# Scatter steps of few columns one by one between the main steps, and a later wait for half of g's copies, in a two-product graph kernel

## The chip, the cores and the metric

The kernel runs on one core of one Trainium2 chip. The metric is the time of one execution on the device in microseconds (us); lower is better.

## What is computed

A graph layer on 5120 nodes with 64 features. `adj` is a dense 5120 x 5120 float32 matrix (105 MB); it is used twice, once transposed and once as it is.

```python
h0 = maximum(layernorm(x), 0)
u = par_u[0] * par_u[1] * (diag_u[:, None] * h0[:2048] @ W_u) + h0[:2048]
i = par_i[0] * par_i[1] * (diag_i[:, None] * h0[2048:] @ W_i) + h0[2048:]
e = concatenate([u, i])
h = adj @ (adj.T @ e)                       # 5120 x 64
out = x + (h - mean(h)) * rsqrt(var(h) + 1e-5) * gamma + beta + h0
```

## The kernel before

`adj` is read once, in ten panels of 512 columns (`panels` = 10, k = 0 to 9). A panel is held in `nat[:, k % 2]` as 40 tiles of 128 rows, so two panels fit at a time. SyncE loads it in ten groups of four tiles (L170), 1 MB each.

For each panel TensorE does two products. The first, `gather(k, g)` (L434), gives g = adj_panel.T @ e, 64 values for each of the panel's 512 columns: 80 matmuls of 256 columns into the PSUM tile `acc1[k % 2]`. VectorE then turns g (`turn_g`, L339), and ScalarE spreads it with 16 copies (`spread_g`, L257, each raises `g_ok` by one) into `g_rep`: the first eight fill slots 0 to 7, the other eight slots 8 to 15. Meanwhile VectorE transposes the panel's tiles in place in blocks of 32 x 32 (`turn`, L333, ten times 128 x 2048; each raises `turned`); seven of a panel's ten stand ahead of `turn_g`, three behind it.

The second product adds adj_panel @ g to h, whose transpose stays in PSUM over all panels. It takes blocks of 32 rows by 64 columns of weights (`g_rep`), four row groups q by two column halves c. Of the 40 tiles, 32 are "main": `main_block` (L442) streams 512 columns, and a main step s of eight blocks is slot s of `g_rep`; there are 16 steps. The other eight tiles are "lo": `lo_block` (L448) streams 256 columns; a lo step r uses slots 2r and 2r + 1, so there are 8 steps of eight blocks. A float32 matmul shows as two matmul records and two weight loads. `h_main[q]` are banks 0 to 3, `h_lo[q]` parts of banks 4 to 7.

TensorE's order is written out by hand at the end of its program. For k = 1 to 8: all eight lo steps (`scatter_lo(k)`), main steps 0 to 7, `gather(k + 1)`, main steps 8 to 15. Panel 0 does its 16 main steps and then its lo steps. In the last panel 12 main steps follow the lo steps, then the first matmuls of the closing layer norm (L513), which need the lo part copied out (`hlo_ok`, four copies of ScalarE released by `lo_done`), then the remaining main steps.

The waits: `scatter_lo(k)` waits for two of the panel's transposes, for all 16 copies and for the cleared `acc1` (`acc_zero`). Main step 0 waits for all ten transposes and the first eight copies, main step 8 for all copies. `lo_done` and `p2_done` tell SyncE which part of the buffer it may load over, in this order in its queue: for panel k the first two groups once `lo_done` has reached k - 1, the other eight once `p2_done` has. `spread_g(k)` waits for `p2_done` of panel k - 2.

Of the kernel before, what the change touches and what calls it, by code (L numbers as in the profile page):

```python
# [13 lines left out]
QUADS = P // Q  # L14
SUB = 4
W = 512
BLOCKS = W // Q
OCT = BLOCKS // 2
WH = W // 2
GROUP = SUB  # L20
LO = 8
MAIN = 16
LO_STEPS = BLOCKS // 2
SPLIT = OCT
# [5 lines left out]
def gnn_kernel(nc, x, adj, w_u, diag_u, par_u, w_i, diag_i, par_i, gamma, beta, out):  # L30
# [5 lines left out]
    groups = tiles // GROUP  # L36
# [4 lines left out]
    last = panels - 1  # L41
# [5 lines left out]
    with ctx:  # L47
# [3 lines left out]
        def sem(name):  # L51
            return ctx.enter_context(nc.semaphore(name))
# [81 lines left out]
        g_ok = sem("g_ok")  # L134
        turned = sem("turned")
        acc_zero = sem("acc_zero")
        lo_done = sem("lo_done")
# [14 lines left out]
        G_COPIES = 16  # L152
# [7 lines left out]
        @block.sync  # L160
        def _(sp):
            def x_load(g):
                a, b = pre_at[g], pre_at[g + 1]
                sp.dma_start(x_sb[:, a:b, :].rearrange("p (s u) c -> p s u c", u=SUB),
                             x_v[:, a // SUB:b // SUB]).then_inc(x_in[g], 16)

            def load(k, g):
                src = adj[GROUP * P * g:GROUP * P * (g + 1), W * k:W * (k + 1)]
                dst = nat[:, k % 2, GROUP * g:GROUP * (g + 1), :]
                sp.dma_start(dst, src.rearrange("(p u) j -> p u j", u=SUB)).then_inc(loaded[k % 2][g], 16)  # L170

            x_load(0)
            for g in range(groups):
                load(0, g)
                if g + 1 < n_pre:
                    x_load(g + 1)
            for g in range(groups):
                load(1, g)
            for k in range(2, panels):
                sp.wait_ge(lo_done, k - 1)  # L180
                for g in range(groups):
                    if GROUP * g == LO:
                        sp.wait_ge(p2_done, k - 1)
                    load(k, g)
            for i, t in enumerate(OUT_TILES):
                sp.wait_ge(o_ok, i + 1)
                sp.dma_start(out_v[:, t // SUB:(t + LO) // SUB],
                             o_sb[:, i].rearrange("p (s u) c -> p s u c", u=SUB)).then_inc(stored, 16)
            sp.wait_ge(stored, 16 * len(OUT_TILES))
# [215 lines left out]
        @block.tensor  # L405
        def _(pe):
            def pre_transpose(g):
                pe.wait_ge(h_ok, g + 1)
                if g >= 1:
                    pe.wait_ge(hT1_ok, g)  # L410
                for t in range(PRE_GROUPS[g]):
                    i = nc.tensor.transpose(hT1_bank(t), h_sb[:, g % 2, t, :], ident[:])  # L412
                i.then_inc(hT1_done, 1)

            def pre_weights(g):
                if g == 0:
                    pe.wait_ge(user_in, 16 * 2)
                if pre_at[g] == user_tiles:
                    pe.wait_ge(item_in, 16 * 2)
                if g >= 1:  # L420
                    pe.wait_ge(e_ok, g)
                pe.wait_ge(hT1_ok, g + 1)
                w = wts[:, 0 if pre_at[g] < user_tiles else 1, :]
                for t in range(PRE_GROUPS[g]):
                    i = nc.tensor.matmul(e_ps[:, t, :], hT1[:, t, :], w, start=True, stop=True)  # L425
                i.then_inc(hw_done, 1)

            def gather(k, g):
                pe.wait_ge(loaded[k % 2][g], 16 * (k // 2 + 1))
                if k >= 2 and g == 0:  # L430
                    pe.wait_ge(acc_zero, k - 1)
                for t in range(GROUP * g, GROUP * (g + 1)):
                    for c in range(2):
                        i = nc.tensor.matmul(acc1[k % 2][half(c), :], e_sb[:, t, :],  # L434
                                             nat[:, k % 2, t, WH * c:WH * (c + 1)],
                                             start=(k < 2 and t == 0), stop=(t == tiles - 1),
                                             skip_group_check=True)
                i.then_inc(p1_done, 1)

            def main_block(k, q, c, i):  # L440
                a = nat[quad(q), k % 2, LO + MAIN * c:LO + MAIN * (c + 1), quad(i)]
                return nc.tensor.matmul(h_main[q][half(c), :], g_rep[quad(q), k % 2, i, :], a,  # L442
                                        start=(k == 0 and i == 0), stop=(k == last and i == BLOCKS - 1),
                                        tile_position=(Q * q, HALF * c))

            def lo_block(k, q, c, i):
                a = nat[quad(q), k % 2, 0:LO, quad(i)]
                return nc.tensor.matmul(h_lo[q][half(c), :], g_rep[quad(q), k % 2, i, :], a,  # L448
                                        start=(k == 0 and i < 2), stop=(k == last and i >= BLOCKS - 2),
                                        tile_position=(Q * q, HALF * c), skip_group_check=True)  # L450

            def scatter_lo(k):
                pe.wait_ge(turned, groups * k + LO // GROUP)
                pe.wait_ge(g_ok, G_COPIES * (k + 1))

                pe.wait_ge(acc_zero, max(k + 1, 2))
                for r in range(LO_STEPS):
                    for c in range(2):
                        for q in range(QUADS):
                            i = lo_block(k, q, c, 2 * r + c)  # L460
                i.then_inc(lo_done, 1)

            def scatter(k, slots):
                if slots[0] == 0:
                    pe.wait_ge(turned, groups * (k + 1))
                    pe.wait_ge(g_ok, G_COPIES * k + G_COPIES // 2)
                if slots[-1] >= OCT:
                    pe.wait_ge(g_ok, G_COPIES * (k + 1))
                for s in slots:
                    for c in range(2):  # L470
                        for q in range(QUADS):
                            i = main_block(k, q, c, s)
                if slots[-1] == BLOCKS - 1:
                    i.then_inc(p2_done, 1)

            pe.wait_ge(ident_ok, 1)
            pre_transpose(0)
            pre_weights(0)
            for g in range(n_pre):
                pe.wait_ge(e_ok, g + 1)  # L480
                first, end = pre_at[g] // GROUP, pre_at[g + 1] // GROUP
                gather(0, first)
                if g == 0:
                    pre_transpose(1)
                if g + 1 < n_pre:
                    pre_weights(g + 1)
                for a in range(first + 1, end):
                    gather(0, a)
                if g + 2 < n_pre:
                    pre_transpose(g + 2)  # L490
            for g in range(groups):
                gather(1, g)
            scatter(0, range(OCT))
            scatter(0, range(OCT, BLOCKS))
            scatter_lo(0)
            for k in range(1, last):
                scatter_lo(k)
                scatter(k, range(SPLIT))
                for g in range(groups):
                    gather(k + 1, g)  # L500
                scatter(k, range(SPLIT, BLOCKS))

            def rows_of(i, t):
                c = (OUT_TILES[i] - LO) // MAIN
                return nc.tensor.matmul(d_ps[i][:, t, :], hT[half(c), (OUT_TILES[i] - LO) % MAIN + t, :, :],  # L505
                                        cen2[half(c), :], start=True, stop=True)

            scatter_lo(last)
            scatter(last, range(12))
            pe.wait_ge(cen2_ok, 1)  # L510
            pe.wait_ge(hlo_ok, QUADS)
            for t in range(LO):
                i = nc.tensor.matmul(d_ps[0][:, t, :], hT_lo[:, t, :, :], cen2[:], start=True, stop=True)  # L513
            i.then_inc(d_done, 1)
            scatter(last, range(12, BLOCKS))
            pe.wait_ge(hA_ok, 2)
            pe.wait_ge(hV_ok, 2)
            pe.wait_ge(g_ok, G_COPIES * panels)
            for i in range(1, len(OUT_TILES), 2):
                for t in range(LO):  # L520
                    a = rows_of(i, t)
                    b = rows_of(i + 1, t)
                a.then_inc(d_done, 1)
                b.then_inc(d_done, 1)
# [22 lines left out]
```

## Time and profile before

| | us |
|---|---|
| time, median of 3 runs | 425.72 (425.12 to 427.82) |
| the profiled execution: its own time | 427.21 |
| its span | 425.4 |
| TensorE matmuls busy | 386.0 (91%) |
| VectorE busy | 270.5 (64%) |
| ScalarE busy | 79.7 (19%) |
| chain that ended last: gather L434, main L442, lo L448 | 36%, 32%, 8% |

The chain that ended last runs back from the last instruction to what released each step. "issue" in it, and as a releaser elsewhere, is time for which the profile names nobody. PE are matmuls, PEld weight loads, DVE VectorE, ACT ScalarE, SPq the queue of SyncE. Matmuls are pipelined and overlap, so their number times their mean is more than the time they take.

### The profile page before, as it was taken

What the parts mean: (1) busy time and instruction counts of PE and PEld (TensorE: products, weight loads), DVE (VectorE), ACT (ScalarE), POOL (GpSimd) and SP (SyncE); (2) the same over time, 40 slices, a digit from 0 to 9 for tenths busy, and PEclk for the clock granted to TensorE, in tenths of its full rate; (3) what the DMA queues carried; (4) which work ended last, traced back from release to release, by engine and by line L of the source; (5) the groups of instructions that cost most, each with busy time, mean ns of one, the idle gap of its engine ahead of it and who ended that gap; (6) DMA issues with size and microseconds to landing.
All of it is one profiled execution on the core that took longest, in us unless ns stands there. A gap on an engine that the chain in (4) does not pass through costs nothing.

```text
span 425.4 us, 12001 instructions
## 1 busy us (share of the span) xinstructions
PE 386.0 (91%) x5640; PEld 230.9 (54%) x5640; DVE 270.5 (64%) x265; ACT 79.7 (19%) x194; POOL 18.5 (4%) x27
## 2 busy tenths in 40 slices
PE   2768999999879999999999999999999999999950
PEld 2445766474435564565556556466555654655550
DVE  2789999911945298089249619907934970991266
ACT  2112141500014006003200600500230060042030
POOL 4324200000000000000000000000000000000000
PEclk9896999999999999999999999999999999999965
DMA  7999990019993993996699299489759929900012
GB/s 208 366 381 387 388 374 8 3 47 393 387 361 124 389 385 105 379 386 222 229 387 366 64 392 386 163 319 387 285 189 388 387 60 392 367 7 3 2 51 74
DMA packets 57201, 108.37 MB, mean 255 GB/s; under 512 B 3360, under 2 KB 5920, under 8 KB 57152
## 3 DMA queue, kind: packets, MB, share of 16 engines
q1 hardware_dynamic: 55552, 107.49, 69.4%
q8 instruction: 44, 0.72, 0.7%
q10 hardware_dynamic: 1472, 0.05, 0.2%
q0 software_dynamic: 128, 0.07, 0.2%
q14 instruction: 5, 0.04, 0.0%
HBM read 106.29 MB, written 1.31 MB: 253 GB/s over the span
## 4 chain that ended last, share of the span: by engine, by line
PE 78%; DVE 10%; SPq 4%; DMA 4%; issue 2%; ACT 2%; DVEq 0%; ACTq 0%
PE bank L434 36%; PE bank L442 32%; PE bank L448 8%; SPq L170 4%; DMA nat<-in_adj 3%; DVE nat L333 2%; PE bank L425 1%; DVE e_sb L328 1%; DVE st L302 1%; DVE e_sb L326 1%; DVE h_sb L309 1%; DVE nat L390 1%; DVE nat L385 1%; DVE nat L395 1%; DVE mv L305 1%
## 5 line engine op out<-in xcount | busy, mean ns | idle before, releaser
L333 DVE STREAM_TRANSPOSE nat<-nat 128x2048 f32<-128x2048 f32 x100 | 221.8, 2276 | 109.4 <-PE bank L434 109.4
L434 PE MATMUL bank<-nat,e_sb 128*64 128x256 f32 x1600 | 183.2, 389 | 7.7 <-DMA nat<-in_adj 4.4
L434 PEld LDWEIGHTS bank<-nat,e_sb 128*64 128x64 f32 x1600 | 115.2, 140 | 76.3 <-issue 10.7
L442 PE MATMUL bank<-nat,g_rep 32*64 32x512 f32 x2560 | 144.6, 589 | 1.0 <-issue 1.0
L257 ACT COPY g_rep<-g_turn 32x256 f32<-32x256 f32 x160 | 64.4, 402 | 271.2 <-DVE g_turn L339 267.6
L442 PEld LDWEIGHTS bank<-nat,g_rep 32*64 32x64 f32 x2560 | 61.6, 132 | 72.8 <-issue 71.5
L448 PE MATMUL bank<-nat,g_rep 32*64 32x256 f32 x1280 | 36.8, 376 | 3.1 <-issue 3.1
L448 PEld LDWEIGHTS bank<-nat,g_rep 32*64 32x64 f32 x1280 | 32.1, 131 | 11.5 <-issue 10.4
L412 PE MATMUL bank<-ident,h_sb 128*64 128x128 f32 x40 | 6.6, 306 | 11.1 <-DVE h_sb L316 11.1
L381 DVE TENSOR_REDUCE ssq<-nat 128x8 f32<-128x512 f32 x5 | 3.4, 681 | 19.8 <-ACT nat L270 19.8
L425 PEld LDWEIGHTS bank<-wts,hT 64*128 64x128 f32 x80 | 10.2, 201 | 4.4 <-issue 4.4
L425 PE MATMUL bank<-wts,hT 64*128 64x64 f32 x80 | 11.2, 290 | 1.5 <-ACT hT L234 1.5
L412 PEld LDWEIGHTS bank<-ident,h_sb 128*64 128x64 f32 x40 | 4.2, 120 | 12.7 <-issue 8.1
L339 DVE STREAM_TRANSPOSE g_turn<-bank 128x256 f32<-128x256 f32 x10 | 4.4, 442 | 6.2 <-PE bank L434 5.8
L234 ACT COPY hT<-bank 64x512 f32<-64x512 f32 x10 | 5.5, 579 | 15.1 <-PE bank L412 15.1
L215 POOL TENSOR_TENSOR x_sb<-x_sb,bet 128x256 f32<-128x256 f32 (+1 forms) x7 | 7.9, 1128 | 4.7 <-DMA bet<-in_L_gnn_ln_beta 4.2
L211 POOL TENSOR_TENSOR x_sb<-x_sb,h_sb 128x256 f32<-128x256 f32 (+1 forms) x7 | 6.7, 960 | 24.8 <-DVE h_sb L316 24.8
L505 PE MATMUL bank<-cen,nat 64*128 64x64 f32 x64 | 5.9, 366 | 1.8 <-ACT nat L281 1.8
L302 DVE BATCH_NORM_STATS2 st<-x_sb 128x6 f32<-128x64 f32 x40 | 5.6, 205 | 3.0 <-DMA x_sb<-in_x 3.0
L505 PEld LDWEIGHTS bank<-cen,nat 64*128 64x128 f32 x64 | 5.8, 277 | 2.6 <-ACT nat L281 2.6
L228 ACT ACTIVATE sd<-mv,eps 128x4 f32<-128x4 f32 (+1 forms) x7 | 2.1, 299 | 20.8 <-DVE h_sb L309 20.7
L270 ACT ACTIVATE nat<-bank 128x512 f32<-128x512 f32 x5 | 2.9, 592 | 15.8 <-PE bank L513 11.0
(34 smaller groups left out, 51.1 us busy)
## 6 DMA issues: line engine op xcount, KB each, us to landing
nat<-in_adj SPq DMA_DIRECT2D x100, 1024.0 KB, 14.2
result<-nat SPq DMA_DIRECT2D x5, 256.0 KB, 2.1
x_sb<-in_x SPq DMA_DIRECT2D x3, 256.0 KB, 11.7
x_sb<-in_x SPq DMA_DIRECT2D x4, 128.0 KB, 9.4
gam<-in_L_gnn_ln_gamma POOLq DMA_DIRECT2D x1, 32.0 KB, 6.4
bet<-in_L_gnn_ln_beta POOLq DMA_DIRECT2D x1, 32.0 KB, 8.0
coef<-in_L_gnn_diag_u ACTq DMA_DIRECT2D x1, 8.0 KB, 2.3
wts<-in_L_gnn_W_u ACTq DMA_DIRECT2D x1, 16.0 KB, 4.0
```

What stands on the lines that cost most here:

```text
L170: sp.dma_start(dst, src.rearrange("(p u) j -> p u j", u=SUB)).then_inc(loaded[k % 2][g], 16)
L211: nc.gpsimd.tensor_tensor(rows, rows, h_sb[:, g % 2, 0:size, :], ALU.add).then_inc(y_step, 1)
L215: nc.gpsimd.tensor_tensor(rows, rows, bet[:].unsqueeze(1).broadcast_to([P, size, d]), ALU.add).then_inc(y_step, 1)
L257: nc.scalar.copy(g_rep[quad(q), k % 2, OCT * c:OCT * (c + 1), Q * a:Q * (a + 1)], g_turn[quad(2 * c + a), :].rearrange("p (s i) -> p s i", ...
L302: step(nc.vector.bn_stats(st1[:, t, :], rows[:, t, :]))
L333: nc.vector.transpose(a, a).then_inc(turned, 1)
L412: i = nc.tensor.transpose(hT1_bank(t), h_sb[:, g % 2, t, :], ident[:])
L425: i = nc.tensor.matmul(e_ps[:, t, :], hT1[:, t, :], w, start=True, stop=True)
L434: i = nc.tensor.matmul(acc1[k % 2][half(c), :], e_sb[:, t, :], nat[:, k % 2, t, WH * c:WH * (c + 1)], start=(k < 2 and t == 0), stop=(t == ...
L442: return nc.tensor.matmul(h_main[q][half(c), :], g_rep[quad(q), k % 2, i, :], a, start=(k == 0 and i == 0), stop=(k == last and i == BLOCK ...
L448: return nc.tensor.matmul(h_lo[q][half(c), :], g_rep[quad(q), k % 2, i, :], a, start=(k == 0 and i < 2), stop=(k == last and i >= BLOCKS - 2),
L505: return nc.tensor.matmul(d_ps[i][:, t, :], hT[half(c), (OUT_TILES[i] - LO) % MAIN + t, :, :], cen2[half(c), :], start=True, stop=True)
```

## The change

`scatter_lo` is cut into `lo_step(k, r)` and `scatter` into `main_step(k, s)`. The order becomes, for k = 1 to 9: lo 0, lo 1, main 0, lo 2, main 1, lo 3, and so on to main 5, lo 7, then main 6, main 7. In panel 0 each of the main steps 8 to 15 is followed by a lo step. Lo steps 0 to 3 wait only for the first eight copies of g; the wait for all 16 stands ahead of lo step 4. The number of matmuls is the same.

```diff
@@ -449,29 +449,41 @@
                                         start=(k == 0 and i < 2), stop=(k == last and i >= BLOCKS - 2),
                                         tile_position=(Q * q, HALF * c), skip_group_check=True)
 
-            def scatter_lo(k):
-                pe.wait_ge(turned, groups * k + LO // GROUP)
-                pe.wait_ge(g_ok, G_COPIES * (k + 1))
-
-                pe.wait_ge(acc_zero, max(k + 1, 2))
-                for r in range(LO_STEPS):
-                    for c in range(2):
-                        for q in range(QUADS):
-                            i = lo_block(k, q, c, 2 * r + c)
-                i.then_inc(lo_done, 1)
-
-            def scatter(k, slots):
-                if slots[0] == 0:
+            def lo_step(k, r):
+                if r == 0:
+                    pe.wait_ge(turned, groups * k + LO // GROUP)
+                    pe.wait_ge(g_ok, G_COPIES * k + G_COPIES // 2)
+
+                    pe.wait_ge(acc_zero, max(k + 1, 2))
+                if 2 * r == OCT:
+                    pe.wait_ge(g_ok, G_COPIES * (k + 1))
+                for c in range(2):
+                    for q in range(QUADS):
+                        i = lo_block(k, q, c, 2 * r + c)
+                if r == LO_STEPS - 1:
+                    i.then_inc(lo_done, 1)
+
+            def main_step(k, s):
+                if s == 0:
                     pe.wait_ge(turned, groups * (k + 1))
                     pe.wait_ge(g_ok, G_COPIES * k + G_COPIES // 2)
-                if slots[-1] >= OCT:
+                if s == OCT:
                     pe.wait_ge(g_ok, G_COPIES * (k + 1))
-                for s in slots:
-                    for c in range(2):
-                        for q in range(QUADS):
-                            i = main_block(k, q, c, s)
-                if slots[-1] == BLOCKS - 1:
+                for c in range(2):
+                    for q in range(QUADS):
+                        i = main_block(k, q, c, s)
+                if s == BLOCKS - 1:
                     i.then_inc(p2_done, 1)
+
+            def scatter_first(k):
+
+                lo_step(k, 0)
+                lo_step(k, 1)
+                for s in range(LO_STEPS - 2):
+                    main_step(k, s)
+                    lo_step(k, s + 2)
+                for s in range(LO_STEPS - 2, SPLIT):
+                    main_step(k, s)
 
             pe.wait_ge(ident_ok, 1)
             pre_transpose(0)
@@ -490,29 +502,33 @@
                     pre_transpose(g + 2)
             for g in range(groups):
                 gather(1, g)
-            scatter(0, range(OCT))
-            scatter(0, range(OCT, BLOCKS))
-            scatter_lo(0)
+            for s in range(OCT):
+                main_step(0, s)
+            for s in range(OCT, BLOCKS):
+                main_step(0, s)
+                lo_step(0, s - OCT)
             for k in range(1, last):
-                scatter_lo(k)
-                scatter(k, range(SPLIT))
+                scatter_first(k)
                 for g in range(groups):
                     gather(k + 1, g)
-                scatter(k, range(SPLIT, BLOCKS))
+                for s in range(SPLIT, BLOCKS):
+                    main_step(k, s)
 
             def rows_of(i, t):
                 c = (OUT_TILES[i] - LO) // MAIN
                 return nc.tensor.matmul(d_ps[i][:, t, :], hT[half(c), (OUT_TILES[i] - LO) % MAIN + t, :, :],
                                         cen2[half(c), :], start=True, stop=True)
 
-            scatter_lo(last)
-            scatter(last, range(12))
+            scatter_first(last)
+            for s in range(SPLIT, 12):
+                main_step(last, s)
             pe.wait_ge(cen2_ok, 1)
             pe.wait_ge(hlo_ok, QUADS)
             for t in range(LO):
                 i = nc.tensor.matmul(d_ps[0][:, t, :], hT_lo[:, t, :, :], cen2[:], start=True, stop=True)
             i.then_inc(d_done, 1)
-            scatter(last, range(12, BLOCKS))
+            for s in range(12, BLOCKS):
+                main_step(last, s)
             pe.wait_ge(hA_ok, 2)
             pe.wait_ge(hV_ok, 2)
             pe.wait_ge(g_ok, G_COPIES * panels)
```

## Rows read from the trace of the kernel before

**Rows 1.** The page's span, busy shares with counts, and the instructions' DMA queue

```profile
span 425.4 us, 12001 instructions
PE 386.0 (91%) x5640; PEld 230.9 (54%) x5640; DVE 270.5 (64%) x265; ACT 79.7 (19%) x194; POOL 18.5 (4%) x27
...
q8 instruction: 44, 0.72, 0.7%
```

**Rows 2.** Chain in order of time, core 0: start us, us, what

```profile
92.52 0.54 SPq L170
...
132.90 0.38 issue
...
137.00 6.87 PE bank L442 x128
...
384.57 0.39 issue
```

**Rows 3.** Timeline of 110 to 210: start, us, engine, line, operation, count, idle before

```profile
125.78 7.12 PE L442 MATMUL bank<-nat,g_rep 32*64 32x512 f32 x128
...
126.38 6.80 ACT L257 COPY g_rep<-g_turn 32x256 f32<-32x256 f32 x16 [40.29 <-DVE g_turn L339]
...
126.66 6.66 DVE L333 STREAM_TRANSPOSE nat<-nat 128x2048 f32<-128x2048 f32 x3
...
133.25 3.29 PEld L448 LDWEIGHTS bank<-nat,g_rep 32*64 32x64 f32 x128 [1.23 <-issue]
133.28 3.71 PE L448 MATMUL bank<-nat,g_rep 32*64 32x256 f32 x128 [0.38 <-issue]
...
136.76 7.11 PE L442 MATMUL bank<-nat,g_rep 32*64 32x512 f32 x128
```

**Rows 4.** Timeline of panels 0 and 1, TensorE matmuls

```profile
74.97 13.99 PE L442 MATMUL bank<-nat,g_rep 32*64 32x512 f32 x256
88.76 7.11 PE L448 MATMUL bank<-nat,g_rep 32*64 32x256 f32 x256
95.66 7.07 PE L442 MATMUL bank<-nat,g_rep 32*64 32x512 f32 x128
```

**Rows 5.** Chain in order of time: L442 behind L448 in panels 3, 4, 7, 8

```profile
172.43 7.58 PE bank L442 x128
...
208.58 3.40 PE bank L442 x54
...
212.03 4.53 PE bank L442 x74
...
315.99 7.46 PE bank L442 x128
...
352.02 2.57 PE bank L442 x48
...
355.55 4.55 PE bank L442 x80
```

**Rows 6.** DMA queues of 209.5 to 210.6, then of 242.4 to 243.6: packets, MB, share

```profile
q1 hardware_dynamic: 212, 0.42, 99.9%
q8 instruction: 1, 0.02, 5.8%
...
q8 instruction: 1, 0.02, 5.6%
```

**Rows 7.** Timeline, weight loads: panel 3, then panel 4

```profile
168.69 3.29 PEld L448 LDWEIGHTS bank<-nat,g_rep 32*64 32x64 f32 x128 [1.24 <-issue]
...
177.21 0.32 PEld L442 LDWEIGHTS bank<-nat,g_rep 32*64 32x64 f32 x16 [0.54 <-issue]
...
204.84 3.29 PEld L448 LDWEIGHTS bank<-nat,g_rep 32*64 32x64 f32 x128 [1.24 <-issue]
...
212.03 0.23 PEld L442 LDWEIGHTS bank<-nat,g_rep 32*64 32x64 f32 x15 [0.93 <-issue]
```

**Rows 8.** Who waited for whom, in total: us, times, longest

```profile
PEld bank L434 <- DMA nat<-in_adj: 7.1, 6, 1.2
```

## The prediction

> **What bounds the kernel now.** I read the page's busy shares first: the matrix engine is busy 386.0 of 425.4 us [rows 1], so what can be won is a gap between its matmuls, or the order in which they stream. Then the chain in order of time, to see which gaps lie on the path [rows 2]. From 125.8 us on it is almost all TensorE: the second half of the 512-column product (L442, from 125.78 [rows 3]), 0.38 us of "issue", the 256-column steps (L448), then L442 again. The 0.38 us comes back before each of the eight `scatter_lo(k)`, k = 2 to 9; first and last stand there. "Issue" only says that the profile names no releaser, so I looked at the timeline around it [rows 3]: the weight loads of L448 start at 133.25, after 1.23 us of idleness, and the sixteenth copy of g (L257) ends at 126.38 + 6.80 = 133.18. This is the wait `g_ok >= 16(k+1)` of `scatter_lo`. The engine is held by the last of ScalarE's copies.
>
> Before 125 us another thing sets the time. `load(2)` can start only when `scatter_lo(0)` is done (SP issues at 92.52 [rows 2]), and `gather(2)` waits six times for its data, the only waits of this kind [rows 8]. What panels 0 and 1 save on TensorE after 92.5 us is lost in that wait.
>
> **The gap.** What would the 512-column steps take if nothing held their successor? In panel 0 sixteen of them run straight into L448 without a wait: 74.97 to 88.76 is 13.79 us, 6.90 for eight, and the 128 records of L448 follow at once [rows 4]. So after 125.78 the next steps could start at 132.68; they start at 133.28. That is 0.60 us per panel, more than the 0.38 that the chain shows, because a matmul's tail overlaps its successor (88.96 against 88.76). Started cold, L448 takes 133.28 to 136.76 = 3.48 us to the next start [rows 3]; in an unbroken stream two phases take 88.76 to 95.66 = 6.90, one 3.45 [rows 4]. Cold start: 0.03.
>
> Steps `lo_step(k, 0..3)` read slots below 8, so they need the first eight copies: 126.38 + 8 x 0.425 = 129.8 us, three us early. The wait on all sixteen moves to step 4, which comes after two 512-column steps or more; they are there at 133.18. Its cover is over 3 us. Gain: 8 x (0.60 + 0.03) = 5.0 us.
>
> **The wait that comes closer.** `main_step(k, 0)` waits for all ten transposes of the panel; behind that wait stands everything else on TensorE. Before, 3.5 us of L448 covered it; now two lo steps, 2 x 3.45 / 8 = 0.86. The last transpose ends at 126.66 + 6.66 = 133.32 [rows 3]. From the end of a releaser to the first matmul is 0.10 (133.18 to 133.28), so the step can start at 133.42, and it is due at 132.68 + 0.86 = 133.54. It fits, by 0.12 us. The weights are not loaded ahead, so I charge a cold start, 0.03 to 0.1 per panel; I take 0.05: 8 x 0.05 = 0.4 us lost. Bounds: 0, and 0.3 per panel (2.4) if the whole first round of loads were late.
>
> **Alternating.** Streaming is the limit in both kinds of step: the rows of panel 0 show a passage from 512 to 256 columns and one back at no cost beyond the steps themselves (13.79 = 16 x 0.862; 6.90 = 16 x 0.431) [rows 4]. I cost the new switches at 0. In panel 0 the sum of steps is the same, so `lo_done` comes at the same time and `load(2)` starts as before: 0.
>
> **Moved behind it.** SP: `lo_done(k)` comes some 5 us later (six 512-column steps, 6 x 0.86, stand ahead of the last lo step). It frees two of ten loads of the panel after next, which is gathered a panel later, tens of us away; SP's queue waits for `p2_done` just behind, and that comes earlier. 0. ScalarE: `lo_done` of the last panel releases four copies (`hlo_ok`), at 6.80 / 16 = 0.43 each 1.7 us; the matmuls that want them stand six 512-column steps behind the last lo step, 5.2 us. 0, with 3.5 us of cover. Reads of `g_rep` end long before `spread_g(k+2)`. 0.
>
> **Instruction blocks.** The stretch of L442 behind L448 is not equally long in all panels. It is 6.87 us in panel 2 [rows 2], but 7.58 and 7.46 in panels 3 and 7, 7.98 (3.40 + 0.05 + 4.53) in panel 4 and 8.08 (2.57 + 0.96 + 4.55) in panel 8 [rows 5]; a break 54 and 48 records deep in the latter two. Surplus: 0.71 + 0.59 + 1.11 + 1.21 = 3.6 us. The page tells why: queue 8 brings 44 packets of instructions, 0.72 MB, for 11280 weight loads and matmuls [rows 1], that is 256 instructions each. By the code a panel has 80 + 128 + 64 matmuls, each of them two matmul records and two weight loads (64 lo blocks show as x128 [rows 3]): 1088 instructions or 4.25 packets, so a boundary moves by 64 per panel and returns after four: panels 3 and 7, 4 and 8. In the stretch 209.5 to 210.6 such a packet is on the DMA engines, which `load` (queue 1) fills to 99.9% [rows 6]; weight loads go on at 212.03 after 0.93 us without any [rows 7].
>
> I assume that a packet is asked for when the sequencer enters the one before, 256 instructions earlier. In panel 4 the break is at instruction 256 + 2 x 54 = 364, so it was asked for near 108. Loads and matmuls of L448 issue at 3.29 us per 256 [rows 7]: 204.84 + 108 x 0.0129 = 206.2, and it was there at 212.0: 5.8 us. In panel 3 the break is one quarter block later (428), asked for at 168.69 + 172 x 0.0129 = 170.9, there at 177.21: 6.3 us. In panel 5 (boundary near 300, asked for at 242) the packet passes at 242.4 to 243.6, ahead of the queue of loads [rows 6], and there is no break: some 3 us.
>
> Now the new order. From the third lo step on, 64 instructions take 0.86 + 0.43 = 1.29 us, so any 256 take 5.2. The sequencer also runs ahead of the array by what its queue holds. The idle times at the gap show it: loads pause 1.23 us, matmuls 0.38, a lead of 0.85. Before, this lead was gone at the start of L448, since the sequencer itself was held; now it is mostly kept. So 5.2 + 0.85 = 6.0 us from asking to need, against 5.8 to 6.3. Surplus after: panels 3 and 7 about 0.3 each, 4 and 8 about 0.1 each, and panels 2 and 6 (boundary near 490; before, 6.5 us of cover and no break, now about 6.1) 0.2 each: 1.2 us. Bounds: 0 where requests slip ahead of the loads as in panel 5; without any lead, 2 x 1.1 + 2 x 0.6 + 2 x 1.0 = 5.4. I take the low value, since both reasons for it have rows. Gain 3.6 - 1.2 = 2.4 us, from +3.6 to -1.8.
>
> The Trainium skill (Runtime: NRT & Kernel Launch, "Instruction fetch mechanics") says that instructions come in 16 KiB blocks of 256 and that crossing into one is mostly hidden. By that the whole term would be 0 and the sum 4.6 us of gain; the block size agrees with the trace (0.72 MB / 44), the hiding does not in four of the panels (0.93 us in panel 4).
>
> **Sum.** -5.0 + 0.4 - 2.4 = -7.0 us. On the profiled execution: span 425.4 to 418.4, its own time 427.2 to 420.2. The median of the runs, 425.7, lies 1.5 below that execution; 425.7 - 7.0 = 418.7 us.
>
> **Rivals.**
> (a) The order of steps leaves the instruction breaks as they are: only the gap is won, 5.0 - 0.4 = 4.6: 421.1. For it: a packet's delay is set by `load` traffic, which is not touched. Against: the cover in panels 4 and 8 grows from 4.8 (147 x 0.0129 + 108 x 0.0268) to 6.0. The rule of the Trainium skill quoted above gives this time too.
> (b) The breaks grow. Without the lead the new order has 5.2 us of cover everywhere, less than the 5.8 of panels 3 and 7 and the 6.5 of panels 2 and 6 before: 1.8 lost, 425.7 - 4.6 + 1.8 = 422.9.
> (c) The transposes take the place of the copies: 0.3 per panel at `main_step(k, 0)` in place of 0.05, 2.0 more: 420.7. With 0.12 us of room this is near.
> (d) The change doesn't do what it says: the gap belongs to the passage from 512 to 256 columns, not to the copies. Then only the blocks gain: 423.3. Panel 0 speaks against it: same passage, no gap.
> (e) Slower: each switch between kinds waits for the tail of the one before, which is 0.20 us (88.96 - 88.76). Panels 1 to 9 have 12 more switches each, panel 0 has 14: 122 x 0.20 = 24.4, 443 us. It decides from 7.0 / 122 = 57 ns on. Against: both passages in panel 0 cost nothing measurable.
>
> **Chances.** Forecast 0.57 (its own range 417 to 420.4), (a) 0.15, (b) 0.10, (c) 0.08, (d) 0.04, (e) 0.06. About 1% (4.3 us) is what a measurement of this kernel can tell from no change, so the border of faster is 421.4. Faster: forecast, (c), two thirds of (a): 0.75. Slower: (e) 0.06, rounded to 0.05 with its mild forms. Same: 0.20. The range 416.8 (all breaks gone, no cold start: 425.7 - 5.0 - 3.6 is 417.1, and a little of scatter) to 422.0 holds the forecast, (a) and (c), 0.80.
>
> **What would show it.** L448 following L442 without "issue" in the chain, and its groups of 16 records between those of L442: the gap. Idle weight loads just before `main_step(k, 0)`: (c). First halves (L442 and L448 together) of equal length, 10.3 us, in all panels: the blocks; over 11 us in panels 2, 3, 6, 7: (b). Start-to-start of a pair of steps above 1.29 us: (e). The forecast is wrong if the lead of the sequencer is lost at the wait for the transposes, or if a switch costs.

## The result, and the profile after

| | before | changed |
|---|---|---|
| median, same comparison, 14 executions each | 427.70 us | 422.69 us |
| ratio, 95% interval | | 0.988 (0.9858 to 0.9902) |
| profiled execution: own time, span | 427.21, 425.4 | 422.58, 420.8 |

The change makes the kernel 5.0 us faster (427.7 x 0.0098 to 0.0142: 4.2 to 6.1). Forecast was 7.0 less, to 418.7, in a range that ended at 422.0; 422.69 lies outside it, 4.0 us above the forecast. Half of that is the base: the median of three that the forecast started from, 425.72, was 2.0 us low. The same kernel before has 427.7 here and 427.8 to 429.1 in the later comparisons. The other half is the gain, 5.0 in place of 7.0.

The profile of the changed kernel, its page:

```profile
span 420.8 us, 12001 instructions
PE 385.0 (91%) x5640; PEld 224.7 (53%) x5640; DVE 270.6 (64%) x265; ACT 79.7 (19%) x194; POOL 18.1 (4%) x27
```

Its chain in order of time, panel 2 and the second half of panel 1, which answers to [rows 2]; then panels 3 and 7, and the end:

```profile
127.52 7.05 PE bank L442 x128
134.57 0.86 PE bank L448 x32
135.43 0.86 PE bank L442 x16
136.29 0.43 PE bank L448 x16
136.72 0.86 PE bank L442 x16
...
143.17 1.85 PE bank L442 x32
145.03 17.42 PE bank L434 x160
...
178.31 0.45 PE bank L448 x4
...
318.55 0.47 issue
...
396.36 3.70 PE bank L442 x64
```

"Issue" before L448 is gone in all eight panels. The last row is the end of the second product: from the start of the second half of panel 1 to there, the kernel before took 404.60 - 125.85 = 278.8 us, this one 400.06 - 127.52 = 272.5. That is 6.2 us less. But the stretch begins 1.67 us later (127.52 against 125.85), and this comes from the very start: the first 512-column step stands at 76.93 in place of 74.97 [rows 4]. Nothing ahead of it was changed. Of the gain, 4.6 us reach the span.

The timeline around the first lo steps, which answers to [rows 3]:

```profile
127.45 7.12 PE L442 MATMUL bank<-nat,g_rep 32*64 32x512 f32 x128
...
128.05 6.81 ACT L257 COPY g_rep<-g_turn 32x256 f32<-32x256 f32 x16 [40.01 <-DVE g_turn L339]
...
128.32 6.66 DVE L333 STREAM_TRANSPOSE nat<-nat 128x2048 f32<-128x2048 f32 x3
134.37 1.07 PE L448 MATMUL bank<-nat,g_rep 32*64 32x256 f32 x32
...
135.23 1.06 PE L442 MATMUL bank<-nat,g_rep 32*64 32x512 f32 x16
136.09 0.64 PE L448 MATMUL bank<-nat,g_rep 32*64 32x256 f32 x16
...
136.52 1.06 PE L442 MATMUL bank<-nat,g_rep 32*64 32x512 f32 x16
```

L448 starts 6.92 us after L442 (134.37 - 127.45), not 7.50, and half a microsecond before the last copy of g ends at 134.86. Main step 0 starts at 135.23, 0.25 after the last transpose (128.32 + 6.66 = 134.98), 0.86 after lo step 0: no wait. A pair of steps takes 136.52 - 135.23 = 1.29 us. A whole panel without a break is 34.79 us long (two starts of `gather` apart), where it was 35.43.

What is left of the breaks shows at 178.31 in panel 3 (0.9 us, by the starts of `gather`) and at 318.55 in panel 7 (1.1 us). And there is a row with no counterpart before, in `gather(5)`:

```profile
231.09 1.49 PEld L434 LDWEIGHTS bank<-nat,e_sb 128*64 128x64 f32 x16 [0.39 <-DMA nat<-in_adj]
```

The last group of the panel's data comes late, by 0.15 us for the matmuls. The waits for data are now nine, not six [rows 8]:

```profile
PEld bank L434 <- DMA nat<-in_adj: 7.6, 9, 1.2
```

### The profile page after: what moved, and what is told of

The parts are those of the page before. It is cut to its first block, busy times and chain, and to the rows that moved or that the text cites. A ratio compares the mean times of both kernels' runs of the same rounds, so it can differ in the third digit from the quotient of the medians.

```text
span 420.8 us, 12001 instructions
## 1 busy us (share of the span) xinstructions
PE 385.0 (91%) x5640; PEld 224.7 (53%) x5640; DVE 270.6 (64%) x265; ACT 79.7 (19%) x194; POOL 18.1 (4%) x27
## 4 chain that ended last, share of the span: by engine, by line
PE 80%; DVE 9%; SPq 4%; DMA 4%; ACT 2%; issue 1%; DVEq 0%; ACTq 0%
PE bank L434 37%; PE bank L442 32%; PE bank L448 8%; SPq L170 4%; DMA nat<-in_adj 3%; PE bank L425 2%; DVE nat L333 2%; DVE e_sb L328 1%; DVE st L302 1%; DVE e_sb L326 1%; DVE nat L390 1%; DVE nat L385 1%; DVE nat L395 1%; DVE h_sb L309 1%; DVE ssq L381 1%
## 5 line engine op out<-in xcount | busy, mean ns | idle before, releaser
L434 PE MATMUL bank<-nat,e_sb 128*64 128x256 f32 x1600 | 183.0, 388 | 7.9 <-DMA nat<-in_adj 4.1
L442 PE MATMUL bank<-nat,g_rep 32*64 32x512 f32 x2560 | 155.5, 589 | 0.0
L434 PEld LDWEIGHTS bank<-nat,e_sb 128*64 128x64 f32 x1600 | 114.6, 139 | 76.5 <-issue 9.9
L442 PEld LDWEIGHTS bank<-nat,g_rep 32*64 32x64 f32 x2560 | 57.8, 131 | 47.8 <-issue 43.0
L448 PE MATMUL bank<-nat,g_rep 32*64 32x256 f32 x1280 | 50.1, 374 | 0.7 <-issue 0.7
L448 PEld LDWEIGHTS bank<-nat,g_rep 32*64 32x64 f32 x1280 | 29.1, 132 | 37.3 <-issue 36.7
L412 PE MATMUL bank<-ident,h_sb 128*64 128x128 f32 x40 | 7.8, 348 | 10.6 <-DVE h_sb L316 10.6
L425 PEld LDWEIGHTS bank<-wts,hT 64*128 64x128 f32 x80 | 11.3, 219 | 4.9 <-issue 4.9
L425 PE MATMUL bank<-wts,hT 64*128 64x64 f32 x80 | 12.3, 309 | 1.5 <-ACT hT L234 1.5
L328 DVE TENSOR_TENSOR e_sb<-e_sb,h_sb 128x256 f32<-128x256 f32 (+1 forms) x7 | 5.7, 807 | 0.2
```

The lines of the kernel that those rows point to most:

```text
L328: nc.vector.tensor_tensor(e, e, h_sb[:, g % 2, 0:size, :], ALU.add).then_inc(e_ok, 1)
```

## Experiments

Two theories to begin with. **A**: ScalarE's copies held TensorE (0.64 us per panel, 5.1 in all), and the rest of the change is what instruction blocks make of it. **B**: the alternation brings the gain, since 256-column steps in a row or the passage to them cost something.

A "break" is the time by which the first half of a panel (its lo steps and main steps 0 to 7) is longer than in a panel where nothing interrupts it. For each version I give the ratio to the kernel before in the same comparison, and from its trace three lengths: the stretch from the start of the second half of panel 1 to the end of the second product, the sum of the breaks of panels 2 to 8, and the waits for data in `gather` of panels 3 to 9. All are sums over the panels' starts of L448, L442 and L434.

| version | time, us | ratio (95%) | stretch | breaks | data |
|---|---|---|---|---|---|
| before (two traces) | 427.7 to 429.1 | 1 | 278.8, 279.1 | 3.6, 4.0 | 0, 0 |
| changed (four traces) | 422.7, 422.6, 421.7, 421.6 | 0.9880, 0.9838, 0.9841, 0.9854 | 272.5, 272.4, 271.1, 273.5 | 2.4, 2.1, 1.1, 2.5 | 0.2, 0.3, 0.1, 1.1 |
| split wait alone (three) | 420.6, 420.7, 420.6 | 0.9824, 0.9794, 0.9833 | 272.3, 271.3, 270.7 | 0.8, 0.7, 0.3 | 1.6, 0.7, 0.4 |
| order alone | 425.6 | 0.9938 (0.9916 to 0.9961) | 276.9 | 1.8 | 0 |
| thin loads, before | 423.9 | 0.9899 (0.9876 to 0.9922) | 275.1 | 0 | 0 |
| thin loads, changed | 419.1 | 0.976 (0.9727 to 0.9793) | 270.0 | 0 | 0 |

### The wait without the order

```diff
 def scatter_lo(k):
     pe.wait_ge(turned, groups * k + LO // GROUP)
-    pe.wait_ge(g_ok, G_COPIES * (k + 1))
+    pe.wait_ge(g_ok, G_COPIES * k + G_COPIES // 2)
     pe.wait_ge(acc_zero, max(k + 1, 2))
     for r in range(LO_STEPS):
+        if 2 * r == OCT:
+            pe.wait_ge(g_ok, G_COPIES * (k + 1))
```

> The order of the kernel before (all eight lo steps, then main steps); only the wait is split: lo steps 0 to 3 wait for eight copies, lo step 4 for all. Theory (the copies hold TensorE, 0.60 to 0.64 us per panel): the eight pauses before L448 are gone, 4.8 to 5.1 us less than before; the breaks at instruction blocks, 3.6 us in the trace of before, shrink by up to 1.5 us since the sequencer keeps its lead; together 5 to 6.5 us less, so the whole gain of the change comes without any alternation. Rival (the pause belongs to the passage from 512 to 256 columns): within 1 us of before.

Measured: 420.62 us against 428.17, ratio 0.9824 (0.9797 to 0.9852), 7.5 us less, more than the 5 to 6.5 expected: the breaks shrink by about 3 us, not by 1.5. The whole gain of the change comes from the wait without any alternation; B is out as the account of it. The chain of a later trace of this version, panels 1 to 3:

```profile
126.68 7.05 PE bank L442 x128
133.73 3.45 PE bank L448 x128
137.18 6.87 PE bank L442 x128
144.05 17.42 PE bank L434 x160
...
168.52 3.45 PE bank L448 x128
171.97 6.91 PE bank L442 x128
```

No "issue", L448 in 3.45 us, and in panel 3 hardly a break: 6.91 where 7.58 stood [rows 5].

### The order without the wait

```diff
 def lo_step(k, r):
     if r == 0:
         pe.wait_ge(turned, groups * k + LO // GROUP)
-        pe.wait_ge(g_ok, G_COPIES * k + G_COPIES // 2)
+        pe.wait_ge(g_ok, G_COPIES * (k + 1))
         pe.wait_ge(acc_zero, max(k + 1, 2))
-    if 2 * r == OCT:
-        pe.wait_ge(g_ok, G_COPIES * (k + 1))
```

> The alternating order of the changed kernel, but lo step 0 waits for all 16 copies, as before the change. Theory: the eight pauses of 0.6 us stay, time within 1.5 us of before, and the rest of the difference is what the blocks of instructions do. Rival (the alternation brings the gain): 4 to 6 us less than before, as the changed kernel.

Measured: 425.63 against 428.17, 2.5 us less. That is between the two expectations. Its chain shows why:

```profile
126.02 7.05 PE bank L442 x128
133.07 0.38 issue
133.46 1.12 PE bank L448 x32
134.58 0.86 PE bank L442 x16
```

The pause stands as before. What this version gains are the breaks, 1.8 us in place of 3.6 to 4.0. So, by this one trace, the order has an effect of its own, on the blocks, where TensorE is held at lo step 0.

### Are the breaks made by load traffic?

Both kernels with the loads of panels 3 to 9 cut to 16 of 512 columns; all else stays, so the second product works on stale numbers.

```diff
 def load(k, g):
-    src = adj[GROUP * P * g:GROUP * P * (g + 1), W * k:W * (k + 1)]
-    dst = nat[:, k % 2, GROUP * g:GROUP * (g + 1), :]
+    w = W if k < 3 else 16
+    src = adj[GROUP * P * g:GROUP * P * (g + 1), W * k:W * k + w]
+    dst = nat[:, k % 2, GROUP * g:GROUP * (g + 1), 0:w]
```

> The kernel before, but the loads of panels 3 to 9 bring 16 of 512 columns, so the output is not the reference's; every instruction of the other engines and every wait stays. Theory (instruction packets are late because load traffic stands ahead of them): the breaks in panels 3, 4, 7 and 8 vanish, all panel periods are 35.43 us, 3.6 us less than before. Rival (the breaks have another cause, such as crossing the block itself): they stay, less than 1 us gained.

> The changed kernel with loads of 16 columns for panels 3 to 9 (output not the reference's), once more, since the first profile of it was disturbed. Theory: all panel periods 34.79 us, 5.1 us less than the kernel before with the same thin loads (423.85 against 428.17 of before), so about 9.4 us less than before. Rival (a price per switch that the breaks hid): periods above 34.9 us.

Measured: 423.85 and 419.14 us. In the first all panels take 35.43 or 35.44 us, in the second all 34.79. The chain of the first (its L443, L449 and L435 are L442, L448 and L434) in panel 3, where 7.58 stood:

```profile
169.80 3.71 PE bank L449 x128
173.51 6.87 PE bank L443 x128
180.38 17.42 PE bank L435 x160
```

The breaks are gone with the traffic, and the pause of 0.39 us stays. The stretch of the kernel before shrinks by 3.7 to 4.0 us, as large as the breaks. Between the two thin versions there is nothing but the pause: 275.1 - 270.0 = 5.1 us, 8 x 0.64, and 4.7 us between the medians, 6.0 by the two ratios (they are from two comparisons). The alternation has no price per switch. (A first run of the second kernel was disturbed, with single executions of 470 and 1639 us and a median of 421.9, and is left out.)

### Do they sit at block boundaries?

```diff
-            pe.wait_ge(ident_ok, 1)
+            for _ in range(128):
+                pe.wait_ge(ident_ok, 1)
             pre_transpose(0)
```

The 128 waits become 64 instructions, 63 more than before, at a place where TensorE has nothing to do.

> The kernel before with 63 more semaphore instructions at the start of TensorE's program, where it waits for data anyway; nothing else. Theory (the breaks come where a block of 256 instructions ends and the next is late): every boundary lies 63 instructions earlier in its panel, so breaks of 0.6 to 1.2 us stand in panels 2, 3, 6 and 7, and none in 4 and 8. Rival (something in panels 3, 4, 7 and 8 themselves, or in the time): they stay in 3, 4, 7 and 8.

Measured: breaks of 0.75, 1.19, 0.80, 1.26 and 1.14 us in panels 2, 3, 6, 7 and 8. Its chain:

```profile
137.75 3.71 PE bank L448 x128
141.47 7.62 PE bank L442 x128
...
177.65 3.40 PE bank L442 x56
181.06 0.13 issue
181.19 4.52 PE bank L442 x72
...
210.56 3.71 PE bank L448 x128
214.28 6.87 PE bank L442 x128
...
285.15 7.66 PE bank L442 x128
```

Panel 2 had no break and has one; panel 4 had one and has none; the break of panel 3 is now 56 records deep, where that of panel 4 was 54 [rows 5]. They move with the count of instructions. In panel 8 I had expected none: its boundary is now 290 instructions behind the first lo step, asked for 34 behind it, and it came late, while panel 4's (302 and 46) did not. In the trace the packet goes onto the DMA engines 3.1 us behind the first L448 of panel 8, and 1.0 us behind that of panel 4. Between "ahead of the loads" and "behind them" lies no sharp line. With 432.72 against 428.98 this version is 3.7 us slower (ratio 1.0086, 1.004 to 1.0132), more than the longer breaks (5.1 against 3.6 to 4.0 us); its first main step stands at 79.01 us, the latest of all. How much of that the added instructions cost wasn't tried.

### How near are the transposes?

The changed kernel with one lo step ahead of main step 0:

```diff
-                lo_step(k, 1)
-                for s in range(LO_STEPS - 2):
+                for s in range(LO_STEPS - 1):
                     main_step(k, s)
-                    lo_step(k, s + 2)
-                for s in range(LO_STEPS - 2, SPLIT):
+                    lo_step(k, s + 1)
+                for s in range(LO_STEPS - 1, SPLIT):
```

> The changed kernel, but with one lo step instead of two ahead of main step 0 (lo 0, main 0, lo 1, main 1 and so on). Theory (main step 0 could start 0.10 us after the last transpose, and had 0.12 us of room): it is due 0.43 us earlier and waits 0.3 us in each of eight panels, which the loop doesn't win back, 2.5 us more than the changed kernel. Rival (the transposes are no bound): no difference.

Measured: 425.06 us, 3.3 more than the changed kernel beside it (421.72) where 2.5 were expected, and a panel of 35.09 us, 0.30 more, as expected. Eight panels make 2.4 us of the 3.3. In the trace `gather(2)`, which waits for its data, also takes 24.6 us in place of 22.7 to 23.0. The timeline names the releaser:

```profile
136.22 0.64 PE L448 MATMUL bank<-nat,g_rep 32*64 32x256 f32 x16
...
136.89 0.24 PEld L442 LDWEIGHTS bank<-nat,g_rep 32*64 32x64 f32 x16 [0.49 <-DVE nat L333]
```

0.30 was worked out from the rows of before (0.43 us earlier, 0.12 of room), so the room of the changed kernel was read rightly too.

### Blocks laid so that no boundary hurts

The split wait alone, with waits for something long done between the matmuls of `gather`, 189 instructions per panel (243 in the first), so that a panel is five blocks.

```diff
                     for c in range(2):
+                        if k >= 2:
+                            n = PADS[k == 2]          # [189, 243]
+                            pad = n // 80 + (2 * t + c < n % 80)
+                            for _ in range(2 * pad if pad else 0):
+                                pe.wait_ge(ident_ok, 1)
                         i = nc.tensor.matmul(acc1[k % 2][half(c), :], e_sb[:, t, :],
```

> The order of before with the split wait, and between the matmuls of gather 243 (panel 2) or 189 (later panels) more semaphore instructions that wait for something long done, so that a panel is five blocks of 256 instructions and each lo step 0 begins at a boundary. Theory: no breaks behind the lo steps, whose sum was 0.7 to 0.8 us in the two traces of the split wait alone; gather keeps its 17.42 us or waits for data up to 0.4 us more per panel, so within 1 us of that version and about 8 us less than before. Rival (semaphore instructions between matmuls hold TensorE): gather grows by over 1 us per panel, slower than the changed kernel.

Measured: 457.09 us, ratio 1.0666. The rival came true. The chain (L448, L454 and L440 are L442, L448 and L434 here):

```profile
138.45 3.45 PE bank L454 x128
141.90 6.87 PE bank L448 x128
148.77 22.07 PE bank L440 x117
```

No break is left in any panel, as the block theory has it, but `gather` takes 22.07 us where it took 17.42: 4.65 us for 189 instructions, 25 ns each. So they are not hidden behind the matmuls of 109 ns (17.42 us for 160).

### Does the alternation cost?

The changed kernel was run three more times, the split wait alone twice more:

> The changed kernel once more, beside the three others. Theory (gap 5.1 us and smaller breaks 1.1 us, as in the two traces; the start of the execution differs from run to run without cause in the change): 5 to 6.5 us less than before. From the main steps of panel 1 to the last main step the trace takes 272 us again, wherever the start lies.

> The order of before with the split wait alone, on the same chip as the changed kernel. Theory 1: the alternation is worth nothing, both are within 1 us of each other. Theory 2 (the alternation costs, since it slows the loads or makes the breaks longer): this one is 2 us less than the changed kernel, as the first comparison of the two medians has it.

> The changed kernel a third time, beside the versions above. Theory: from the main steps of panel 1 to the last main step 271.8 to 272 us again, breaks only in panels 3 and 7 (0.5 to 1.2 us) and small ones in 2 and 6, and 5 to 7 us less than before.

The changed kernel had 422.55 and 421.72 us, 6.6 and 7.3 less than before, more than the interval of the first comparison had it (4.2 to 6.1); their own intervals, 0.9795 to 0.9881 and 0.9811 to 0.987, overlap with it. In the last one the break of panel 3 (0.20 us) and the stretch (271.1 us) were smaller than expected. The kernel before as a run of its own shows what a trace may differ in without any change:

> The kernel before as a run of its own, for a second trace. Ratio 1.00; the breaks in panels 3, 4, 7 and 8 stay at the same instructions, their sum 3 to 4.5 us; the first main step starts anywhere between 74.5 and 77.5 us.

429.25 us, ratio 1.0003; the first main step at 77.68 us, slightly beyond what I expected, breaks of 0.99, 0.87, 0.87 and 1.26 us in the same four panels. Then both ends and two halves on one chip:

```diff
 def scatter_first(k):
-    lo_step(k, 0)
-    lo_step(k, 1)
-    for s in range(LO_STEPS - 2):
-        main_step(k, s)
-        lo_step(k, s + 2)
-    for s in range(LO_STEPS - 2, SPLIT):
-        main_step(k, s)
+    for r in range(LO_STEPS):
+        lo_step(k, r)
+    for s in range(SPLIT):
+        main_step(k, s)
```

is `alt_panel0` (alternation in panel 0 alone), and

```diff
             for s in range(OCT, BLOCKS):
                 main_step(0, s)
-                lo_step(0, s - OCT)
+            for r in range(LO_STEPS):
+                lo_step(0, r)
```

is `alt_rest` (alternation in panels 1 to 9 alone).

> The changed kernel, the one end of this comparison. About 6 us less than before; if the alternation costs, 1 to 2 us more than the version that has only the split wait.

> Split wait, no alternation: the other end. Theory 1 (longer breaks in panels 3 and 7 under alternation): 1 to 2 us less than the changed kernel, breaks under 0.6 us each. Theory 2 (no difference, earlier medians were scatter): within 0.7 us of it.

> Split wait, alternation in panels 1 to 9 alone. Theory 1: as the changed kernel, with breaks of 0.5 to 1.2 us in panels 3 and 7. If panel 0 is what costs: as the split wait alone.

> Split wait, alternation in panel 0 alone. Theory 1: as the split wait alone, 1 to 2 us less than the changed kernel. If panel 0 is what costs, through a later start of the loads of panel 2: as the changed kernel, with the first main step of panel 0 and the second half of panel 1 further than 50.6 us apart.

Measured: 421.57 (0.9824 to 0.9884), 420.61 (0.9816 to 0.9851), 420.92 and 420.96 us. The intervals overlap. In the two comparisons that had both, the split wait alone was 1.9 and 1.0 us below the changed kernel, with overlapping intervals each time; its first median lies 2.1 us below the first one of the changed kernel, but that is across two comparisons. So a cost of the alternation is likely, but not clear of the scatter. `alt_rest` has a break of 0.79 us in panel 3, and none in panel 7, where theory 1 expected one. The five traces with alternation in panels 1 to 9 have breaks of 1.4 us in panels 3 and 7 together on average, the four without it 0.5. That is 0.9 us, and it goes the way of theory 1; panel 0 has no part that can be seen. That the breaks are the whole difference is not shown, since single traces scatter by more.

Why they are longer shows in the time at which the packet comes. DMA queues of the changed kernel, 176.0 to 177.0 us; L448 of that panel starts at 169.29:

```profile
q8 instruction: 1, 0.02, 6.4%
```

and of the split wait alone (third run), 173.5 to 174.5 us; L448 starts at 168.31:

```profile
q8 instruction: 1, 0.02, 6.0%
```

In both, the microsecond ahead of it has no such packet; narrower windows have it start between 176.0 and 176.1, and between 173.8 and 173.9. So it starts 6.7 us after the start of the panel's L448 in the one, 5.5 in the other. Over all traces it is 6.0 to 6.7 us with alternation (five traces) and 5.4 to 5.7 without (four), and in panel 7, 5.7 to 6.8 and 5.3 to 5.7. The eight lo steps in a row bring TensorE sooner to the instruction at which it is asked for: if that is 256 instructions ahead, its weight load stands 2.2 us after the start of L448 in panel 3, and 3.0 with alternation. The place where the packet is needed, 432 instructions in, is reached at nearly the same time: 0.86 + 5 x 1.29 + 0.86 + 0.22 = 8.4 us and 3.45 + 176 x 0.0268 = 8.2 us after that start. And where there is a break of 0.2 us or more, in whatever version with full loads, the weight loads go on 1.0 to 1.6 us after the packet has left its DMA engine. With thin loads it has left 2.0 us or more before it is needed.

## Why the prediction was right and wrong

**The gap**: right. 0.60 per panel and 0.03 of cold start were forecast, 0.64 measured (35.43 to 34.79), by the copies and nothing else, as the first experiment shows. **The transposes**: the mechanism right, the charge of 0.05 per panel too much; main step 0 starts on time, and the room ends where the rows of before put it. Both together: 4.6 forecast, 5.1 measured. **Alternating** at no price: right, 1.29 us per pair, and a thin version with no break.

**The base**: the first step that failed. The sum was taken off the median of three executions, 425.7, though the profiled one had 427.2; the kernel before has 427.7. That is 2.0 of the 4.0 us by which the forecast is off. With 427.7 the same sum gives 420.7, and the range, moved with it, ends at 424.0.

**Instruction blocks**: the second step that failed, in the size of the breaks that stay. That they are late blocks is shown by two experiments. "Panels 3 and 7 about 0.3 each" came out at 0.6 and 1.0 (four traces: 0.87, 0.53, 0.20, 0.86 in panel 3 and 1.11, 1.14, 0.81, 0.78 in panel 7). The cover had it wrong. I had set 6.0 us, 5.2 between two weight loads 256 instructions apart and 0.85 for the lead of the sequencer, against 5.8 to 6.3 us from asking to having. But those 5.8 to 6.3 were measured from weight load to weight load. Measured in the same way, two traces of before have 6.3 and 6.5 us in panel 3, 6.3 and 6.6 in panel 7; four of the changed kernel have 5.3 to 6.0 and 6.3 to 6.7, against 5.2 us of cover. So the packet doesn't take longer than before; the lead does not help by 0.85 us in every panel. It may have helped in panels 4 and 8, where the packet starts 2.1 to 2.5 us after the weight load 256 instructions ahead and not 3.3 to 3.8 (0.1 us of break forecast, 0 measured). How much of this is the lead and how much the load traffic of the moment is not separated. The 0.2 us for panels 2 and 6 each came out at 0.24 and 0.20 on average, but from single values between 0 and 0.82, so that agreement is partly luck. In all 2.0 us of breaks stay, not 1.2, out of 3.8: a gain of 1.8 us, not 2.4.

**Moved behind it**: the third. "0" for SyncE overlooked what the shorter first half does to the eight groups that wait for `p2_done`. I had noted that `p2_done` comes earlier, but not that `gather` follows it sooner, by 0.1 to 1.9 us in the first pair of traces. Its last groups are late by 0.4 us per execution on average (0.1 to 1.1), where both traces of before have 0. In the split wait alone one `gather` waited 1.2 us. No run changes this time alone; with thin loads the waits are gone.

Sum by the traces: 5.1 + 1.8 - 0.4 = 6.5 us, against 7.0. The comparisons of medians give 5.0, 6.6, 7.3 and 6.2; their four intervals have 0.9858 to 0.9870 in common, 5.6 to 6.1 us. So of the 4.0 us that the forecast is off, the base makes 2.0 and the terms 0.5. The remaining 1.5, by which the first comparison lies below the traces, isn't settled. The start of the execution differs by up to 4 us from trace to trace (first main step between 74.97 and 79.01 us, for the changed kernel 76.2 to 77.5), with no relation to the version that I could see; the trace of before on which the sum was built is one of the two earliest.

Of the rivals, (b) with 422.9 came nearest in time, by luck: its gain of 2.8 us is far from the measured 5.0, and the low base makes up for it. In gain (a) came nearest, 4.6 us, but for another reason: the breaks did change, they are gone in panels 4 and 8. What (b) had right is 5.2 us of cover against about 6 in panels 3 and 7. The rule quoted there from the Trainium skill (Runtime: NRT & Kernel Launch, "Instruction fetch mechanics"), that crossing a block is mostly hidden, holds here where the DMA engines are free: not one break in either thin version. Under load traffic it does not: up to 1.3 us a crossing.

The lowest medians are those of the split wait alone, without the new order: 420.6 or 420.7 us in three comparisons.

## What to carry to other kernels

A wait for "all" in front of work that begins with half of it is worth splitting by itself; a reordering that comes with it deserves a run of its own, since here it brought nothing on top that could be measured. When a stretch on the path gets shorter, look at every transfer that is released at its start and needed at its end, not only at those whose release is moved. Take the base of a forecast from more than three executions, and put the scatter of its start into the range. When a delay was measured between two records, measure its cover between the same kind of records.

## What was not expected of the hardware

TensorE's instructions come in packets of 256 (44 packets for 11280 loads and matmuls), and with the DMA engines full a packet that is asked for too late stops TensorE for up to 1.3 us, at the same instruction in every trace of a version; 63 instructions more at the start of the program move the stops to other panels. The order of the work decides how late it is: the same instructions gave breaks of 3.6 to 4.0 us (in one piece, held), 1.8 (alternating, held), 1.1 to 2.5 (alternating, not held) and 0.3 to 0.8 (in one piece, not held). And an instruction that only waits for something long done costs TensorE 25 ns between matmuls of 109 ns (4.65 us for 189).
